# Two graph layers on eight cores: the bias rows built by TensorE, tap loads split, and the opening and middle put in a new order

## The chip, the cores and the metric

One Trainium2 chip, all eight NeuronCores of it. Each core works on two of the sixteen graphs, and no core sends anything to another. The metric is the device time of the slowest core in microseconds; the median of several executions counts.

## The reference

For each graph, x is 512 nodes by 128 features and adj is 512 by 512 of zeros and ones. Two layers follow each other, each ending in a layer norm over the features.

```python
# layer 0, a gated message layer
h      = relu(bn1(conv1d(x^T, w1)))                     # one tap
x_conv = relu(bn2(conv1d(h, w2, 17 taps)) + x^T)^T
s      = x @ w_se.T + b_se                              # three columns
A      = exp(-(|s_n|^2 + |s_m|^2 - 2 s_n.s_m)) * adj
x_nmp  = A @ relu(x @ w_msg.T + b_msg)
gi, gh = [x_conv, x_nmp] @ w_ih.T + b_ih, x @ w_hh.T + b_hh
r, z   = sigmoid(gi_r + gh_r), sigmoid(gi_z + gh_z)
n      = tanh(gi_n + r * gh_n)
x      = layernorm(x + (1 - z) * n + z * x)
# layer 1, graph attention
v      = x @ W.T + bW
e      = leaky(v @ wai + (v @ waj)^T + biases), only where adj > 0
x      = layernorm(x + softmax(e, with a sink) @ v)
```

## The kernel before

A graph's features lie on the 128 partitions and its 512 nodes along the free axis. Every engine has a list of steps written out by hand, and runs them strictly in that order; semaphores join the lists. So the order in a list decides what waits behind what.

Opening. SyncE issues the loads on its queue in the order x of graph 0, `first` (the weights of conv1 and of the messages), eight near taps in one transfer, nine far taps in one, x of graph 1, then adjacency and the rest. ScalarE's queue carries `cols` and `rows`; `rows` is the bias row repeated for 128 partitions in the host's memory. TensorE runs six matmuls on zeros (`start_warm`, L1317), then `conv1(0)` (L1334), four message chunks (L1345), four more matmuls on zeros, and `conv2_shared_plain(0)` (L1360).

The 17-tap convolution is computed for even and odd nodes apart, from three parts of half the length. One part, the shared one, uses the sum of a tap of even and a tap of odd position, and `sum_taps` on VectorE (L1001) forms these sums: 0 to 3 from the near taps, 4 to 7 from the far ones. The other two parts (`conv2_even`, nine taps, and `conv2_odd`, eight) take weights and data split in a high and a low half, so that each tap is three matmuls (L1145 to L1147).

Distances. The three columns s become rows of U and V: ten small steps on GpSimd (`distance_columns`, L334 to L353), `uv_turn` on TensorE (L1172), two copies by ScalarE (L568, L485), one matmul for each of four chunks (`distances`, L1184), `exp_dist` on ScalarE (L492), `mask_AT` on VectorE (L889), and for chunk 1 of graph 1 on GpSimd (L391). `aggregate` (L1247) sums the messages.

Gates. `rz_sums` brings x and the aggregate into the r and z gates (L1231), and `conv_rz` the convolution (L1238). The r gate is `tr` (L523), the z gate `tz` (L531), then `tz3` (L539), the n gate `nn` (L546). GpSimd forms `x_part` from `tz3` (`x_times`, L363), VectorE subtracts (`y_sum`, L813), and `y_turn` on TensorE (L1257) transposes y. TensorE's list after the convolution of graph 0 is aggregate, message, turn_W, hidden gate, rz_sums, uv_turn(1), conv_rz, two distances, n_sum, conv_n, two distances, nine shared taps of graph 1, y_turn(0). Two masks that stand in the lists need the adjacency of graph 1, the transfer issued last: `edge_mask(1, 1)` on GpSimd before `distance_columns(1)`, and `edge_mask(1, 0)` and `(1, 2)` on VectorE before `messages(1, 1)`.

## Time and profile before

| | |
|---|---|
| median of 3 runs | 85.4 us (85.06 to 85.91) |
| the profiled execution | 85.5 us |
| its span, slowest core (core 0) | 83.7 us |
| spans of all cores | 82.3 to 83.7 us |
| TensorE busy | 72.7 us (87%), 404 matmuls |
| VectorE, ScalarE, GpSimd busy | 51.7, 47.4, 32.8 us |
| DMA | 7.37 MB, all loads before 29 us |
| GB/s moved in slices 4 to 9 of 40 (about 6 to 19 us) | 231, 297, 358, 263, 229, 329 |

The span is what lies between the first and the last instruction of a core; 1.8 us of the execution lie outside it. Busy time of TensorE is modelled, and matmuls overlap, so starts are compared here, not sums of durations. A timeline row gives the start, the busy time, the engine, the line, the operation with its tiles, how many instructions were merged, and in brackets the idle time before it and what ended it.

### The profile page before, as it was taken

To read this page: it belongs to the slowest core of one execution; us is meant where nothing else is said; L and a number is where in the kernel's file an instruction comes from. 1 tells how busy PE (TensorE), PEld (TensorE's weight loads), DVE (VectorE), ACT (ScalarE), POOL (GpSimd) and SP (SyncE) were. 2 spreads that over 40 slices of the span, in tenths; PEclk is the share of its full clock that TensorE was granted. 3 is DMA by queue.
4 is the path that set the end of the run, shared out by engine and by line. 5 is a ranking of instruction groups with operands and counts; after the bars stand their busy time and mean duration, and the time that the engine had idled before them with its cause. 6 is when DMAs were issued, how large, how long until landed. Compare 5 with 4: busy or idle time off the path is not lost. (4 is left out here: it accounts for less than half of the span.)

```text
span 83.7 us, 1440 instructions; the slowest of 8 cores (82.3 to 83.7 us)
## 1 busy us (share of the span) xinstructions
PE 72.7 (87%) x404; PEld 54.4 (65%) x405; DVE 51.7 (62%) x171; ACT 47.4 (57%) x94; POOL 32.8 (39%) x64
## 2 busy tenths in 40 slices
PE   4859999989999997999999999999969889599700
PEld 1127687876884752444999946999849778387600
DVE  1000996499989590044886894081399796929980
ACT  2604794055480851588503578951994999799400
POOL 5160899997038198009205100000331623040460
PEclk9999999999999999999999999999999999999995
DMA  0979999899994000000000000000000000000124
GB/s 9 264 159 231 297 358 263 229 329 347 293 289 162 12 4 0 4 0 0 4 8 0 0 0 0 0 0 0 0 0 0 0 8 4 0 0 0 36 89 125
DMA packets 4647, 7.37 MB, mean 88 GB/s; under 512 B 416, under 2 KB 1952, under 8 KB 4640
## 3 DMA queue, kind: packets, MB, share of 16 engines
q1 hardware_dynamic: 4352, 7.15, 29.4%
q10 hardware_dynamic: 288, 0.14, 0.6%
q8 instruction: 3, 0.05, 0.2%
q14 instruction: 4, 0.03, 0.1%
HBM read 6.76 MB, written 0.52 MB: 87 GB/s over the span
## 5 line engine op out<-in xcount | busy, mean ns | idle before, releaser
L1145 PE MATMUL bank<-hh,wh 128*128 128x256 f32 x43 | 13.2, 308 | 0.0
L1147 PE MATMUL bank<-hh,wl 128*128 128x256 f32 x43 | 12.1, 281 | 0.0
L1146 PE MATMUL bank<-hl,wh 128*128 128x256 f32 x43 | 12.1, 281 | 0.0
L1308 PE MATMUL bank<-z,attention_space 128*128 128x128 f32 x64 | 8.2, 280 | 1.2 <-ACT attention_space L579 1.1
L1145 PEld LDWEIGHTS bank<-hh,wh 128*128 128x128 f32 x43 | 8.1, 189 | 1.5 <-issue 1.5
L1308 PEld LDWEIGHTS bank<-z,attention_space 128*128 128x128 f32 x64 | 7.6, 191 | 1.9 <-ACT attention_space L579 1.3
L363 POOL TENSOR_TENSOR x_part<-tz,xT 128x256 f32<-128x256 f32 (+1 forms) x3 | 2.8, 924 | 14.8 <-ACT tz L539 14.8
L1146 PEld LDWEIGHTS bank<-hl,wh 128*128 128x128 f32 x43 | 8.1, 189 | 0.2 <-issue 0.2
L1147 PEld LDWEIGHTS bank<-hh,wl 128*128 128x128 f32 x43 | 8.1, 189 | 0.0
L1247 PE MATMUL bank<-AT,msg 128*128 128x512 f32 x16 | 7.2, 592 | 0.0
L613 ACT ACTIVATE attention_space<-attention_space,z_att 128x512 f32<-128x512 f32 x8 | 5.7, 719 | 1.4 <-DVE amin L985 1.3
L1001 DVE TENSOR_TENSOR attention_space<-attention_space 128x512 f32<-128x512 f32 x2 | 1.7, 858 | 7.1 <-DMA attention_space<-weights_dram 7.1
L1317 PE MATMUL bank<-blank 128*128 128x512 bf16 x12 | 4.8, 546 | 1.5 <-DVE blank L710 1.2
L787 DVE SCALAR_TENSOR_TENSOR q<-tr,ghb 128x256 f32<-128x256 f32 (+1 forms) x3 | 1.5, 512 | 7.3 <-ACT tr L523 7.3
L410 POOL TENSOR_TENSOR rstd<-var_eps,half_power 128x1 f32<-128x1 f32 (+1 forms) x5 | 3.3, 675 | 6.9 <-DVE var_eps L945 6.9
L492 ACT ACTIVATE E<-bank 128x512 f32<-128x512 f32 x8 | 4.4, 593 | 2.5 <-PE bank L1184 2.5
L561 ACT ACTIVATE attention_space<-attention_space,neg_max 128x512 f32<-128x512 f32 x8 | 5.7, 713 | 0.2 <-issue 0.2
L373 POOL TENSOR_TENSOR rstd<-var_eps,half_power 128x2 f32<-128x2 f32 (+1 forms) x3 | 2.8, 930 | 6.8 <-DVE var_eps L832 6.7
L985 DVE CUSTOM_DVE_ANT_0 attention_space<-adj_in,bank 128x512 f32<-128x512 f32 x8 | 5.3, 679 | 0.2
L889 DVE TENSOR_TENSOR AT<-E,adjT 128x512 f32<-128x512 f32 x7 | 4.7, 689 | 0.4 <-ACT E L492 0.3
L1295 PE MATMUL bank<-ident,attention_space 128*128 128x128 f32 x32 | 4.6, 277 | 0.2
L1247 PEld LDWEIGHTS bank<-AT,msg 128*128 128x128 f32 x16 | 2.9, 190 | 2.9 <-issue 2.9
(142 smaller groups left out, 178.7 us busy)
## 6 DMA issues: line engine op xcount, KB each, us to landing
adjT<-adjT_dram SPq DMA_DIRECT2D x2, 1024.0 KB, 14.4
adj_in<-adj_dram SPq DMA_DIRECT2D x2, 1024.0 KB, 16.9
attention_space<-weights_dram SPq DMA_DIRECT2D x1, 576.0 KB, 8.0
xT<-xT_dram SPq DMA_DIRECT2D x2, 256.0 KB, 5.9
attention_space<-weights_dram SPq DMA_DIRECT2D x1, 512.0 KB, 6.7
gate_w<-weights_dram SPq DMA_DIRECT2D x1, 384.0 KB, 12.0
out_dram<-out_sb SPq DMA_DIRECT2D x1, 256.0 KB, 2.3
attention_space<-weights_dram SPq DMA_DIRECT2D x1, 192.0 KB, 11.7
```

Source lines behind the costliest of these rows:

```text
L492: act.activation(E[:, c % 2, :], (B_A, B_B)[c % 2][:], ACT.Exp).then_inc(s["E_done"], 1)
L561: act.activation(scores[:, c, :], scores[:, c, :], ACT.Exp, bias=neg_max[:, c:c + 1], accum_out=row_sum[:, c:c + 1]).then_inc(s["p_done"], 1)
L613: act.activation(scores[:, c, :], ajm[:, c, :], ACT.Prelu, bias=z_att[:, c, AI:AI + 1], scale=-1.0, alpha=ALPHA).then_inc(s["e_done"], 1)
L889: dve.tensor_tensor(AT[:, c, :], E[:, c % 2, :], adjT[:, g, c, :], ALU.mult).then_inc(s[f"AT_done{c}"], 1)
L985: dve.tensor_tensor_reduce(out=ajm[:, c, :], in0=no_edge[:, g, c, :], in1=AJ_BANK[g][:], scale=1.0, scalar=3.0e38, op0=ALU.add, op1=ALU.mi ...
L1145: pe.matmul(out, w[0], r[0], start=start, stop=False)
L1146: pe.matmul(out, w[0], r[1], start=False, stop=False)
L1147: return pe.matmul(out, w[1], r[0], start=False, stop=stop)
L1247: last = pe.matmul(B_A[:], msg[:, c, :], AT[:, c, :], start=c == 0, stop=c == C - 1)
L1295: last = pe.transpose(chunk(P_BANK[g][c], m), scores[:, c, m * P:(m + 1) * P], ident[:])
L1308: last = pe.matmul(chunk(OUT_BANK[g][c], c), pT[:, c, m * P:(m + 1) * P], z[:, g, m, :], start=m == 0, stop=m == C - 1)
L1317: pe.matmul(bank[:], blank[:, 0:P], blank[:], start=True, stop=True)
```

## The change

- `rows` is no longer loaded for 128 partitions. One row of 262 numbers is loaded, and `rows_everywhere` on TensorE multiplies it with a column of ones; `rows_out` on ScalarE copies it out ahead of `h_out(0)`. What waited for the load of `rows` now waits for that copy.
- `first` moves from SyncE's queue to ScalarE's, between `cols` and the row. `start_warm` has eight matmuls, not six.
- The near taps come in two transfers of four, ordered so that each can be summed by itself; the sums are formed as 0 and 1, 2 and 3, 4 to 7. The far sum stands ahead of the low halves on VectorE.
- On TensorE `uv_turn(0)` stands ahead of all taps of `conv2_even(0)`, and the four distances at other places between the taps. `message(1, 1)` stands ahead of `aggregate(0)`.
- The gates take x first, then the convolution, then the aggregate (`rz_hidden`, `conv_rz`, `rz_messages`), and `uv_turn(1)` and both n matmuls come behind them. The last two distances of graph 1 stand among and behind the shared taps.
- ScalarE: `h_out(1)` earlier, `z_gate(0)` directly behind `r_gate(0)`, `exp_dist(1, 1)` behind `n_gate(0)`.
- GpSimd: `distance_columns(1)` ahead of `edge_mask(1, 1)`. VectorE: `messages(1, 1)`, `h_odd_low(1)` and others ahead of the edge masks of graph 1.

The diff, with unchanged lines, declarations and the renamed waits left out:

```diff
@@ -95,6 +95,7 @@
...
         gru_half = sb("gru_half", [P, 3])
+        row, ones = sb("row", [1, AUG + D + 2]), sb("ones", [1, P])
         rows = sb("rows", [P, AUG + D + 2])
@@ -176,21 +177,24 @@
...
         def tap_even(a):
-            return a if a < NEAR else FAR + a - NEAR
+            return 4 * (a // 2) + a % 2 if a < NEAR else FAR + a - NEAR
         def tap_odd(a):
-            return NEAR + a if a < NEAR else FAR + EVEN - NEAR + a - NEAR
+            return 4 * (a // 2) + 2 + a % 2 if a < NEAR else FAR + EVEN - NEAR + a - NEAR
+
+        SUMMED = ((0, 2), (2, 4), (4, ODD))
...
         first_loaded, W_loaded = sem("first_loaded"), sem("W_loaded")
-        cols_loaded, rows_loaded = sem("cols_loaded"), sem("rows_loaded")
+        cols_loaded, row_loaded = sem("cols_loaded"), sem("row_loaded")
+        ones_set, rows_mm, rows_ready = sem("ones_set"), sem("rows_mm"), sem("rows_ready")
         x_loaded = [sem(f"x_loaded{g}") for g in range(G)]
...
         adjT_loaded = [sem(f"adjT_loaded{g}") for g in range(G)]
-        taps_loaded, gates_loaded = [sem(f"taps_loaded{k}") for k in range(2)], sem("gates_loaded")
+        taps_loaded, gates_loaded = [sem(f"taps_loaded{k}") for k in range(3)], sem("gates_loaded")
         hidden_loaded = sem("hidden_loaded")
@@ -240,9 +244,9 @@
...
             sp.dma_start(xT[:, 0, :], xT_dram[0]).then_inc(x_loaded[0], 16)
-            sp.dma_start(first[:, 0:FIRST - 1], w_dram[:, 0:FIRST - 1]).then_inc(first_loaded, 16)
-            sp.dma_start(raw_w[:, 0:FAR, :], taps[:, 0:FAR, :]).then_inc(taps_loaded[0], 16)
-            sp.dma_start(raw_w[:, FAR:HH, :], taps[:, FAR:HH, :]).then_inc(taps_loaded[1], 16)
+            sp.dma_start(raw_w[:, 0:NEAR, :], taps[:, 0:NEAR, :]).then_inc(taps_loaded[0], 16)
+            sp.dma_start(raw_w[:, NEAR:FAR, :], taps[:, NEAR:FAR, :]).then_inc(taps_loaded[1], 16)
+            sp.dma_start(raw_w[:, FAR:HH, :], taps[:, FAR:HH, :]).then_inc(taps_loaded[2], 16)
             sp.dma_start(xT[:, 1, :], xT_dram[1]).then_inc(x_loaded[1], 16)
@@ -420,8 +424,8 @@
             fold_gate_biases()
             h_difference(1)
             weights_low("hh")
+            distance_columns(1)
             edge_mask(1, 1)
-            distance_columns(1)
             mask_AT(1, 1)
             x_times(0)
             norm_scale(0)
@@ -442,12 +446,13 @@
...
                 if name == "sums":
-                    act.wait_ge(taps_summed[0], 1)
-                    act.wait_ge(taps_summed[1], 1)
+                    for part in taps_summed:
+                        act.wait_ge(part, 1)
                 elif name == "hh":
...
                 else:
-                    act.wait_ge(taps_loaded[name == "far"], 16)
+                    for part in (taps_loaded[2:] if name == "far" else taps_loaded[:2]):
+                        act.wait_ge(part, 16)
                 act.activation(wh[:, RANGE[name], :], raw_of(name), ACT.Copy).then_inc(high[name], 1)
@@ -602,7 +607,13 @@
...
                 act.dma_start(cols[:], cols_dram).then_inc(cols_loaded, 16)
-                act.dma_start(rows[:], rows_dram).then_inc(rows_loaded, 16)
+                act.dma_start(first[:, 0:FIRST - 1], w_dram[:, 0:FIRST - 1]).then_inc(first_loaded, 16)
+                act.dma_start(row[:], rows_dram).then_inc(row_loaded, 16)
+
+            def rows_out():
+
+                act.wait_ge(rows_mm, 1)
+                act.activation(rows[:], B_C[:, 0:AUG + D + 2], ACT.Copy).then_inc(rows_ready, 1)
@@ -625,6 +636,7 @@
...
             x_high(0)
+            rows_out()
             h_out(0)
@@ -636,25 +648,25 @@
             U_out(0)
             exp_dist(0, 0)
             exp_dist(0, 1)
+            h_out(1)
             exp_dist(0, 2)
             exp_dist(0, 3)
             weights_high("hh")
-            h_out(1)
             h_odd_high(1)
             conv_relu(0)
             h_difference_high(1)
             aggregate_out(0)
+            message_relu(1)
             W_out()
             hidden_n(0)
-            message_relu(1)
             U_out(1)
             V_out(1)
             r_gate(0)
+            z_gate(0)
             exp_dist(1, 0)
-            exp_dist(1, 1)
-            z_gate(0)
             z_gate_3(0)
             n_gate(0)
+            exp_dist(1, 1)
             exp_dist(1, 2)
             exp_dist(1, 3)
             hidden_n(1)
@@ -708,6 +720,7 @@
...
                 dve.memset(blank[:], 0.0).then_inc(blank_set, 1)
+                dve.memset(ones[:], 1.0).then_inc(ones_set, 1)
                 dve.memset(first[:, FIRST - 1:FIRST], 0.0).then_inc(pad_zeroed, 1)
@@ -989,52 +1002,53 @@
             def negate_aj():
                 dve.wait_ge(cols_loaded, 16)
-                dve.wait_ge(rows_loaded, 16)
+                dve.wait_ge(rows_ready, 1)
                 dve.tensor_scalar(att_w[:, AJ:AJ + 1], att_w[:, AJ:AJ + 1], -1.0, None, ALU.mult).then_inc(aj_negated, 1)
                 dve.tensor_scalar(att_b[:, AJ:AJ + 1], att_b[:, AJ:AJ + 1], -1.0, None, ALU.mult).then_inc(aj_negated, 1)
             def sum_taps(k):
                 dve.wait_ge(taps_loaded[k], 16)
-                at = slice(NEAR * k, NEAR * k + NEAR)
-                even, odd = tap_even(NEAR * k), tap_odd(NEAR * k)
-                dve.tensor_tensor(raw_sums[:, at, :], raw_w[:, even:even + NEAR, :], raw_w[:, odd:odd + NEAR, :],
+                begin, end = SUMMED[k]
+                even, odd, n = tap_even(begin), tap_odd(begin), end - begin
+                dve.tensor_tensor(raw_sums[:, begin:end, :], raw_w[:, even:even + n, :], raw_w[:, odd:odd + n, :],
                                   ALU.add).then_inc(taps_summed[k], 1)
             setup()
             sum_taps(0)
             messages(0, 0)
             messages(0, 1)
+            sum_taps(1)
+            sum_taps(2)
+            h_difference_low(0)
             weights_low("near")
-            sum_taps(1)
-            h_difference_low(0)
             weights_low("far")
             negate_aj()
             messages(1, 0)
             shift_x(0)
-            x_low(1)
+            shared_sum(0)
             mask_AT(0, 0)
             mask_AT(0, 1)
-            shared_sum(0)
+            centre_W()
             mask_AT(0, 2)
+            mask_AT(0, 3)
             shift_x(1)
             edge_mask(0, 3)
-            mask_AT(0, 3)
             edge_mask(0, 2)
+            conv_sum_up(0)
+            h_odd_low(1)
+            messages(1, 1)
             edge_mask(0, 0)
             edge_mask(0, 1)
-            centre_W()
-            conv_sum_up(0)
-            h_odd_low(1)
+            h_difference_low(1)
+            x_low(1)
+            fold_att_const()
             edge_mask(1, 0)
             edge_mask(1, 2)
-            h_difference_low(1)
-            messages(1, 1)
-            fold_att_const()
             edge_mask(1, 3)
             n_hidden(0)
+            n_sum(0)
             mask_AT(1, 0)
-            n_sum(0)
             n_times(0)
             y_sum(0)
             mask_AT(1, 2)
@@ -1215,28 +1229,37 @@
...
-            def rz_sums(k, gates):
-
+            def rz_hidden(k, gates):
...
                 pe.wait_ge(split["hh"], 1)
-                pe.wait_ge(gates_loaded, 16)
-                pe.wait_ge(s["xn_done"], g + 1)
+                pe.wait_ge(s[f"xl_done{g}"], 1)
                 for a in gates:
...
                     three(RZ[k][a], weight(HH + a), [p[:, at] for p in x_parts(g)], a == 0 or g < G - 1, False)
-                    pe.matmul(RZ[k][a], gate_w[:, IH_MSG + a, :], xn[:, at], start=False, stop=False)
+
+            def rz_messages(k, gates):
+
+                g, at = PARTS[k][0], nodes(k)
+                pe.wait_ge(gates_loaded, 16)
+                pe.wait_ge(s["xn_done"], g + 1)
+                for a in gates:
+                    last = pe.matmul(RZ[k][a], gate_w[:, IH_MSG + a, :], xn[:, at], start=False, stop=g < G - 1)
+                if g < G - 1:
+                    last.then_inc(s["rz_mm"], 1)
...
                 g, at = PARTS[k][0], nodes(k)
+                pe.wait_ge(gates_loaded, 16)
                 pe.wait_ge(s["xc_done"], g + 1)
                 for a in (0, 1):
-                    last = pe.matmul(RZ[k][a], gate_w[:, IH_CONV + a, :], xc[:, at], start=False, stop=a > 0 or g < G - 1)
-                last.then_inc(s["rz_mm"], 1)
+                    last = pe.matmul(RZ[k][a], gate_w[:, IH_CONV + a, :], xc[:, at], start=False, stop=g == G - 1 and a > 0)
+                if g == G - 1:
+                    last.then_inc(s["rz_mm"], 1)
@@ -1318,7 +1341,13 @@
...
                 pe.wait_ge(blank_set, 1)
-                warm_up(B_HN, 6)
+                warm_up(B_HN, 8)
+
+            def rows_everywhere():
+
+                pe.wait_ge(ones_set, 1)
+                pe.wait_ge(row_loaded, 16)
+                pe.matmul(B_C[:, 0:AUG + D + 2], ones[:], row[:], start=True, stop=True).then_inc(rows_mm, 1)
@@ -1331,6 +1360,8 @@
...
                 pe.wait_ge(x_loaded[g], 16)
+                if g:
+                    pe.wait_ge(rows_ready, 1)
                 pe.matmul(CONV1_BANK[g][:], first[:, 0:D], xT[:, g, :], start=True, stop=True).then_inc(s["conv1_mm"], 1)
@@ -1355,10 +1386,11 @@
...
                 pe.wait_ge(h_zeroed, 2)
-                for a in range(ODD):
-                    pe.wait_ge(taps_summed[a >= NEAR], 1)
-                    pe.matmul(B_Z[:, 0:HALF], raw_sums[:, a, :], odd_h(a), start=a == 0, stop=False)
-                pe.wait_ge(taps_loaded[1], 16)
+                for part, (begin, end) in enumerate(SUMMED):
+                    pe.wait_ge(taps_summed[part], 1)
+                    for a in range(begin, end):
+                        pe.matmul(B_Z[:, 0:HALF], raw_sums[:, a, :], odd_h(a), start=a == 0, stop=False)
+                pe.wait_ge(taps_loaded[2], 16)
                 last = pe.matmul(B_Z[:, 0:HALF], raw_w[:, tap_even(ODD), :], odd_h(ODD), start=False, stop=True)
@@ -1401,34 +1434,32 @@
             conv2_shared_plain(0)
             conv1(1)
             message(1, 0)
-            conv2_even(0, 0, 3)
             uv_turn(0)
-            conv2_even(0, 3, 6)
+            conv2_even(0, 0, 4)
             distances(0, 0)
             distances(0, 1)
-            conv2_even(0, 6, EVEN)
+            conv2_even(0, 4, 8)
             distances(0, 2)
-            conv2_odd(0, 0, 3)
+            conv2_even(0, 8, EVEN)
+            conv2_odd(0, 0, 2)
             distances(0, 3)
-            conv2_odd(0, 3, 6)
-            conv2_odd(0, 6, ODD)
+            conv2_odd(0, 2, ODD)
+            message(1, 1)
             aggregate(0)
-            message(1, 1)
             turn_W()
             hidden_gate(0)
-            rz_sums(0, (0,))
-            rz_sums(0, (1,))
+            rz_hidden(0, (0, 1))
+            conv_rz(0)
+            rz_messages(0, (0, 1))
             uv_turn(1)
-            conv_rz(0)
+            n_sum(0)
+            conv_n(0)
             distances(1, 0)
             distances(1, 1)
-            n_sum(0)
-            conv_n(0)
+            conv2_shared(1, 0, 6)
             distances(1, 2)
+            conv2_shared(1, 6, EVEN)
             distances(1, 3)
-            conv2_shared(1, 0, 3)
-            conv2_shared(1, 3, 6)
-            conv2_shared(1, 6, EVEN)
             y_turn(0)
             conv2_even(1, 0, 3)
             hidden_gate(1)
@@ -1440,8 +1471,10 @@
...
             conv2_odd(1, 6, ODD)
-            rz_sums(2, (0, 1))
-            rz_sums(1, (0, 1))
+            rz_hidden(2, (0, 1))
+            rz_messages(2, (0, 1))
+            rz_hidden(1, (0, 1))
+            rz_messages(1, (0, 1))
             conv_rz(1)
@@ -1486,7 +1519,7 @@
...
         [np.asarray(L0_gnn_conv1_w)[:, :, 0].T, np.asarray(L0_gnn_w_msg).T, np.asarray(L0_gnn_w_se).T,
-         taps[:, 0:8:2].reshape(D, -1), taps[:, 1:8:2].reshape(D, -1), taps[:, 8::2].reshape(D, -1),
+         taps[:, [0, 2, 1, 3, 4, 6, 5, 7]].reshape(D, -1), taps[:, 8::2].reshape(D, -1),
          taps[:, 9::2].reshape(D, -1), np.asarray(L0_gnn_w_hh).T,
@@ -1496,7 +1529,7 @@
...
                                                     L1_gnn_baj, L1_gnn_bai)])
-    rows = np.broadcast_to(rows, (D, rows.size))
+    rows = rows[None]
```

## Rows read from the trace of the kernel before

**Rows 1.** All cores: span and mean granted clock of TensorE.
```profile
core 0: 83.7 us, clock 0.986
...
core 2: 82.3 us, clock 1.000
```

**Rows 2.** Timeline of TensorE, core 0, opening: start, duration, line, count.
```profile
1.17 2.74 PE L1317 MATMUL bank<-blank 128*128 128x512 bf16 x6 [1.17 <-DVE blank L710]
5.21 2.07 PE L1334 MATMUL bank<-xT,first 128*128 128x512 f32 x2 [1.30 <-DMA first<-weights_dram]
...
8.84 1.47 PE L1317 MATMUL bank<-blank 128*128 128x512 bf16 x4
10.14 3.80 PE L1360 MATMUL bank<-h,attention_space 128*128 128x256 f32 x16
...
16.62 0.60 PE L1172 MATMUL bank<-ident,uv 128*48 128x128 f32 x4
```

**Rows 3.** Timeline of core 2, the same opening: TensorE and VectorE.
```profile
4.42 1.13 PE L1334 MATMUL bank<-xT,first 128*128 128x512 f32 x2 [0.50 <-DMA first<-weights_dram]
...
10.50 0.69 DVE L1001 TENSOR_TENSOR attention_space<-attention_space 128x512 f32<-128x512 f32 x1
...
11.25 2.08 PE L1360 MATMUL bank<-h,attention_space 128*128 128x256 f32 x8 [0.35 <-DVE attention_space L1001]
...
14.48 0.61 PE L1345 MATMUL bank<-first,xT 128*128 128x132 f32 x4
```

**Rows 4.** DMA issues of core 0: KB each, us from issue to landing.
```profile
rows<-rows_dram ACTq DMA_DIRECT2D x1, 131.0 KB, 4.3
first<-weights_dram SPq DMA_DIRECT2D x1, 129.5 KB, 4.0
```

**Rows 5.** Timeline of GpSimd, core 0: distance columns of graph 0.
```profile
10.15 1.06 POOL L334 CAST uv<-msg_raw 128x24 fp32r<-128x24 f32 x1 [0.35 <-DVE msg_raw L754]
...
15.04 0.24 POOL L353 TENSOR_SCALAR uv<-uv 128x8 f32<-128x8 f32 x1
```

**Rows 6.** Timeline of TensorE, core 0, middle.
```profile
22.56 0.38 PE L1145 MATMUL bank<-hh,wh 128*128 128x256 f32 x1
...
24.43 3.60 PE L1247 MATMUL bank<-AT,msg 128*128 128x512 f32 x8
...
33.57 0.60 PE L1172 MATMUL bank<-ident,uv 128*48 128x128 f32 x4 [0.62 <-issue]
34.01 1.88 PE L1238 MATMUL bank<-xc,gate_w 128*128 128x512 f32 x4
...
42.36 0.60 PE L1257 MATMUL bank<-ident,y 128*128 128x128 f32 x4
```

**Rows 7.** Timeline of ScalarE, core 0, middle.
```profile
34.21 0.59 ACT L568 ACTIVATE U<-bank 16x512 fp32r<-16x512 f32 x1 [2.55 <-PE bank L1172]
...
35.93 0.69 ACT L523 ACTIVATE tr<-bank,gru_half 128x512 f32<-128x512 f32 x1 [0.52 <-PE bank L1238]
36.51 1.08 ACT L492 ACTIVATE E<-bank 128x512 f32<-128x512 f32 x2
...
38.20 0.72 ACT L539 ACTIVATE tz<-tz,three_col 128x512 f32<-128x512 f32 x1
39.29 0.73 ACT L546 ACTIVATE nn<-q,cols 128x512 f32<-128x512 f32 x1 [0.37 <-DVE q L796]
```

**Rows 8.** Timeline of core 0, middle: GpSimd and VectorE.
```profile
37.67 1.40 POOL L391 TENSOR_TENSOR AT<-E,adjT 128x512 f32<-128x512 f32 x1 [4.20 <-ACT E L492]
...
39.04 1.28 POOL L363 TENSOR_TENSOR x_part<-tz,xT 128x512 f32<-128x512 f32 x1
...
40.91 0.69 DVE L813 TENSOR_TENSOR y<-x_part,nn 128x512 f32<-128x512 f32 x1
```

**Rows 9.** Timeline of TensorE, core 2, middle.
```profile
23.81 3.60 PE L1247 MATMUL bank<-AT,msg 128*128 128x512 f32 x8
...
40.89 0.60 PE L1257 MATMUL bank<-ident,y 128*128 128x128 f32 x4
```

More of the change, by code:

```diff
@@ L202, in resnorm_kernel @@
         bn_ready, gru_ready = sem("bn_ready"), sem("gru_ready")
-        taps_summed = [sem(f"taps_summed{k}") for k in range(2)]
+        taps_summed = [sem(f"taps_summed{k}") for k in range(3)]
         high = {name: sem(f"high_{name}") for name in RANGE}
@@ L400, in z_biased @@
                 pool.wait_ge(s["z_scaled_done"], k)
-                pool.wait_ge(rows_loaded, 16)
+                pool.wait_ge(rows_ready, 1)
                 pool.tensor_tensor(z[:, g, cs, :], z[:, g, cs, :],
@@ L920, in z_rows @@
                 dve.wait_ge(s["rstd_done"], k + 1)
-                dve.wait_ge(rows_loaded, 16)
+                dve.wait_ge(rows_ready, 1)
                 for c in chunks(k):
@@ L991, in negate_aj @@
                 dve.wait_ge(cols_loaded, 16)
-                dve.wait_ge(rows_loaded, 16)
+                dve.wait_ge(rows_ready, 1)
                 dve.tensor_scalar(att_w[:, AJ:AJ + 1], att_w[:, AJ:AJ + 1], -1.0, None, ALU.mult).then_inc(aj_negated, 1)
@@ L1396, in _ @@
             start_warm()
+            rows_everywhere()
             conv1(0)
```

## The prediction

> **What bounds the kernel now.** I read the spans of all cores first, then TensorE's timeline, then what its long waits hang on. Core 0 is the slowest at 83.7 us and core 2 the fastest at 82.3 [rows 1]. TensorE is issued to almost without a gap from about 10 us to 42 us: the opening runs straight into the convolution, and in the middle the only idle time that core 0 shows is 0.62 us ahead of `uv_turn(1)` [rows 2, 6]. So the middle costs what TensorE's own work costs, plus every wait that the order puts in it. Behind `y_turn(0)` nothing of the kernel changes much: core 0 takes 83.7 - 42.36 = 41.3 us from there to its end, core 2 takes 82.3 - 40.89 = 41.4 us [rows 1, 6, 9]. I therefore predict the start of `y_turn(0)` on the slowest core, add 41.35, and add the 1.8 us that the profiled execution (85.5 us) has outside its span. That execution is 0.1 above the median of 85.4, and I leave the difference alone.
>
> Three stretches make up that start: T, the start of `uv_turn(0)` (16.62 on core 0); from there to `aggregate(0)` (24.43, so 7.81); from there to `y_turn(0)` (42.36, so 17.93, and 17.08 on core 2) [rows 2, 6, 9].
>
> **The opening.** The cores begin in two ways. On core 2 `conv1(0)` takes 1.13 us, on core 0 2.07 us for the same two matmuls [rows 2, 3]: 2.4 and 1.2 GHz, though the granted clock of both openings is reported as full. Three of eight cores (2, 3, 4) are at the higher level by then, five are not. On core 0 the six matmuls on zeros run at the lower level (2.74 us), and the rise comes about 9.5 us, inside the second set of four, which takes 1.30 to the next start (at the lower level it would be 1.7, at the higher 0.87).
>
> What the change does on a core that begins slowly: `first` takes the place that `rows` had, second on ScalarE's queue with the same issue time. That load took 4.3 us to land where `first` took 4.0 [rows 4], so I expect `first` 0.3 later, 0 to 0.6, and the row close behind it. `rows_everywhere` is one more f32 matmul of 262 columns; `conv1(0)` has 512 in about 1.9, so this is 0.95 at the lower level, 0.45 at the higher. Together +1.25, of which about half is won back because more of the opening then lies behind the rise of the clock: +0.65. From 10.14 core 0 goes without a pause through the shared part, `conv1(1)` and `message(1, 0)` to about 15.5 (16.62 less three taps of 0.37). That gives 15.5 + 0.65 = 16.1. GpSimd must be ready too: the ten distance steps took 15.28 - 10.15 = 5.1 us beside a busy VectorE [rows 5], and start about 0.5 later with the messages, so they are done at 15.7, just under it. The copy `rows_out` (0.4, an estimate from 0.59 for 512 columns of U in rows 7) hides under `conv1(0)`; the extra issue on ScalarE's queue hides before x lands.
>
> On a core that begins fast, TensorE instead waits for the far sum: it stood 0.35 us for it on core 2, where the sum began at 10.50 and the second half of the shared part at 11.25 [rows 3]. The load ahead of the far taps shrinks by the 131 KB of `rows`, some 0.4 us, an estimate from the 229 to 358 GB/s of the profile's table. That start becomes 10.85, and `message(1, 0)` ends at 14.85 - 0.4 = 14.4; with the later landings of other cores 14.4 to 14.8. The far sum's earlier place on VectorE is worth nothing there, since it began at the landing already, and nothing on the slow cores, where TensorE arrives later than the sum.
>
> Two more matmuls on zeros fill 0.85 us of the 1.3 us gap ahead of `conv1(0)` [rows 2], so more cores should begin fast. The Trainium skill (TensorE: Matmul & The Clock Gate, Part 1) has the engine start at the lower level and sustained matmul activity lift it; by that rule all eight could begin fast, which is a rival below. By the rows I expect at least one of the eight to rise only during the messages: T = 15.6, with 14.6 (all fast) and 16.1 (as slow as now) as bounds.
>
> On queues the Trainium skill says (DMA: Bandwidth & Descriptors, Issuing engines are not separate DMA queues) that loads of different issuers run on the same 16 DMA engines and interleave. By that moving `first` to another queue gains nothing, and the two rows agree, 4.3 against 4.0.
>
> **The convolution of graph 0.** `uv_turn(0)` now waits ahead of all 17 taps, not behind three: +3 x 0.37 = +1.1 (five taps take 24.43 - 22.56 = 1.87, so 0.37 each) [rows 6]. The copies of V and U hide behind four taps, not three: -0.35. So 7.81 + 0.75 = 8.55. `message(1, 1)` ahead of `aggregate(0)` costs nothing by itself, it only changes places. `h_out(1)` between the exponentials fills ScalarE's idle time.
>
> **From `aggregate(0)` to `y_turn(0)`.** For TensorE alone this is 17.1 (core 2; 17.93 on core 0 holds the 0.62 wait). That wait comes from the adjacency of graph 1, behind which GpSimd and VectorE stood; the new order removes it: with the messages at about +2.2 us and 2.4 to 5.1 us for the steps, they are done by +7.3, and `uv_turn(1)` is due at about +10.1 (33.57 - 24.43 - 0.62 = 8.5, plus 1.7 for `conv_rz` in front of it, less 0.1). Worth -0.6 on core 0, nothing on core 2.
>
> But y itself comes later, by ScalarE and GpSimd. Follow their lists from +10.1. U's copy starts 0.64 behind `uv_turn` [rows 6, 7]: +10.75. U and V 0.6 each, +11.95; `r_gate` and `z_gate` 0.65 each, +13.25; `exp_dist(1, 0)` 0.54, +13.8; `tz3` 0.7, +14.5; `n_gate` 0.7, +15.2; and only now `exp_dist(1, 1)`, +15.75 [durations from rows 7]. On GpSimd `mask_AT(1, 1)` stands ahead of `x_times(0)` and needs just that exponential: 1.40, then `x_times` 1.28, then `y_sum` on VectorE 0.69 [rows 8]: +19.15. Before, the exponential stood ahead of the z gate, the mask ended as `tz3` did, and `x_part` was ready in time: y was complete at 41.6, and TensorE came for it at 42.36. Now TensorE arrives at +17.1, or +17.4 as its shared taps also wait for the z gate, and stands for 1.7 us at `y_turn(0)`. Behind it, in TensorE's list, is everything of graph 1's convolution; VectorE stands at `y_sum` meanwhile, with the masks and norm steps behind that. I take 19.1, bounds 17.4 (y in time after all) and 19.6.
>
> **The sum.** 15.6 + 8.55 + 19.1 = 43.25, against 42.36. Plus 41.35 is a span of 84.6, plus 1.8 is **86.4 us**: 1.0 later than now. In terms against core 0: opening -1.0, place of the taps +0.75, adjacency wait -0.6, wait for y +1.7, rounding +0.05.
>
> **Rivals.**
> 1. All eight cores begin fast. For it: three do already, and the gap shrinks. Against it: even the work from 5.21 on did not raise core 0 for four microseconds. T = 14.6, so 85.4, no change (84.9 to 85.8). Chance 0.20.
> 2. Faster than before: y is not late. This turns on one place, GpSimd's list: if x_part is ready within 17.4 of `aggregate(0)`, because the n gate and the exponential come 1.7 us sooner than my chain has them, the whole order pays. With T from 14.6 to 15.6 that is 83.7 to 84.7; I write 84.0. For it: GpSimd is idle when the exponential comes, and VectorE has its n sum ready 0.4 us before my n gate starts, so the chain is ScalarE's list alone; if `r_gate` gets through before the two copies of U and V, it is 1.2 us shorter. Against it: the list has the copies first, and all its durations are measured. Chance 0.20.
> 3. The change does not do what it says in the opening: `first` on ScalarE's queue shares its turn with the near taps and lands 1 us later still, and every core waits. It decides once `first` lands later than 6 us. Then T = 16.6 and 87.4. Chance 0.10.
> The forecast, with T from 15.2 to 16.1, spans 86.0 to 86.9 and has 0.50.
>
> **From cases to numbers.** What a measurement of this kernel can tell from no change is about 1%, so below 84.5 is faster and above 86.25 slower. The forecast case puts two thirds of its chance above 86.25, rival 3 all of it: slower 0.42. Rival 1 and the rest of the forecast make no change, 0.39 with a little of rival 2; faster is 0.19. The range, 84.2 to 87.2, leaves out the quicker half of rival 2 and the slower half of rival 3. The forecast case alone: 85.9 to 86.9.
>
> **What would show it.** In the trace after: `uv_turn(0)` on the slowest core at 15.6; `aggregate(0)` 8.5 behind it; no idle ahead of `uv_turn(1)`; GpSimd's `mask_AT(1, 1)` waiting for E until about +15.8 and `x_times` right behind it; an idle time of TensorE of 1.5 to 2 us ahead of `y_turn(0)`, released by y; 41.4 us from there to the end. The prediction is wrong if that idle time is under half a microsecond, or if T is under 14.4 on all cores. A GpSimd slowed by VectorE at `mask_AT(1, 1)` would make it worse. The Trainium skill (SBUF — State Buffer, Who interferes with whom) has a VectorE instruction with two SBUF inputs and a GpSimd one that reads SBUF blocking each other; `n_times` falls on that mask, and by the rule the later one would wait for the other, up to 0.8 us.

## The result, and the profile after

The changed kernel takes **89.3 us** (median of 4 runs, 88.75 to 89.91) against 85.4: a ratio of 1.0475, 95% interval 1.0416 to 1.0533. It is slower by 3.9 us where 1.0 was forecast, and outside the range. Ratios and intervals, here and below, but not medians, leave out runs in a slower state (two of e2's five, one of e9's twelve, at 94.15 us, and three of the 22 of the kernel before beside e9 to e11). The profiled execution, 89.9 us, has these spans:

```profile
core 0: 83.3 us, clock 0.995
core 1: 88.1 us, clock 0.949
core 2: 83.1 us, clock 1.000
core 3: 85.8 us, clock 0.964
core 4: 87.8 us, clock 0.952
core 5: 83.4 us, clock 1.000
core 6: 86.9 us, clock 0.986
core 7: 86.5 us, clock 0.987
```

Before, they lay within 1.4 us of each other [rows 1]; now they lie 5 us apart. Cores 0, 2 and 5 are where the cores of before are, so most of the loss is no fixed price of the new order. The same three stretches as in the prediction show where it lies (starts on TensorE, us):

| | before, core 0 | forecast | after, core 0 | after, core 1 | after, core 4 |
|---|---|---|---|---|---|
| T, `uv_turn(0)` | 16.62 | 15.6 | 14.48 | 19.27 | 17.43 |
| to `aggregate(0)` | 7.81 | 8.55 | 9.07 | 9.09 | 9.09 |
| to `y_turn(0)` | 17.93 | 19.1 | 18.32 | 18.31 | 18.31 |
| to the end | 41.3 | 41.35 | 41.4 | 41.4 | 42.96 |

Two cells hold nearly all of the error: T on core 1, and the end on core 4.

**The opening.** TensorE on core 1, then on core 0 (start, duration, line, count, and in brackets the idle time ahead and what ended it):

```profile
1.17 3.31 PE L1340 MATMUL bank<-blank 128*128 128x512 bf16 x8 [1.17 <-DVE blank L722]
7.24 0.99 PE L1350 MATMUL bank<-row,ones 1*128 1x262 f32 x2 [2.77 <-DMA row<-rows_dram]
8.17 2.07 PE L1365 MATMUL bank<-xT,first 128*128 128x512 f32 x2
...
13.50 4.17 PE L1392 MATMUL bank<-h,attention_space 128*128 128x256 f32 x16
...
19.27 0.60 PE L1186 MATMUL bank<-ident,uv 128*48 128x128 f32 x4
```
```profile
5.10 0.67 PE L1350 MATMUL bank<-row,ones 1*128 1x262 f32 x2 [0.68 <-DMA row<-rows_dram]
5.84 1.12 PE L1365 MATMUL bank<-xT,first 128*128 128x512 f32 x2
...
8.57 3.79 PE L1392 MATMUL bank<-h,attention_space 128*128 128x256 f32 x16
...
14.48 0.60 PE L1186 MATMUL bank<-ident,uv 128*48 128x128 f32 x4 [0.35 <-issue]
```

These answer to [rows 2, 3]. Core 1 stands 2.77 us for the row, core 0 0.68. The row is 1 KB, but it is issued behind `first` on ScalarE's queue, and both are late on core 1: the row ends its wait at 7.24, and `first` lands about 7.8. (On core 4 the row is there at 5.05, and `first` alone is what `conv1(0)` waits for, until 7.71.) `first` among the DMA issues (KB, us from issue to landing), core 1:

```profile
first<-weights_dram ACTq DMA_DIRECT2D x1, 129.5 KB, 6.6
```

Over cores 0 to 7 it is 4.6, 6.6, 4.5, 6.0, 6.5, 4.4, 5.7 and 4.0 us; before, on SyncE's queue, it was 3.2 to 4.2. T is 14.1 to 14.6 on cores 0, 2 and 5, 17.0 to 19.3 on the others. On core 1 the late load is about half of the difference, and the clock the other half. Core 7 has `first` in 4.0 but begins at the lower level (2.08 us for `conv1(0)`) and has 17.67. On core 1 it is 5.33 us from `conv1(0)` to `conv2_shared_plain(0)`, on core 0 2.73, and two stretches of TensorE on core 1 (us; busy time and count of its matmuls; granted clock, DMA share, GB/s) show the lower level until past 14 us, behind the long wait:

```profile
4.50:7.50 3.00, 0.26 (x1) 0.99 0.90 193
7.50:14.50 7.00, 7.00 (x19) 0.51 0.96 291
```

**The middle.** TensorE, ScalarE, GpSimd and VectorE of core 0, which answer to [rows 6 to 8]:

```profile
23.10 0.61 PE L1376 MATMUL bank<-first,xT 128*128 128x132 f32 x4
23.55 3.60 PE L1270 MATMUL bank<-AT,msg 128*128 128x512 f32 x8
...
33.08 0.60 PE L1186 MATMUL bank<-ident,uv 128*48 128x128 f32 x4
...
41.87 0.66 PE L1280 MATMUL bank<-ident,y 128*128 128x128 f32 x4 [1.04 <-DVE y L826]
```
```profile
33.72 0.59 ACT L573 ACTIVATE U<-bank 16x512 fp32r<-16x512 f32 x1 [4.58 <-PE bank L1186]
...
37.19 0.73 ACT L551 ACTIVATE nn<-q,cols 128x512 f32<-128x512 f32 x1
37.81 0.60 ACT L497 ACTIVATE E<-bank 128x512 f32<-128x512 f32 x1
```
```profile
38.49 1.29 POOL L395 TENSOR_TENSOR AT<-E,adjT 128x512 f32<-128x512 f32 x1 [7.03 <-ACT E L497]
39.75 1.27 POOL L367 TENSOR_TENSOR x_part<-tz,xT 128x512 f32<-128x512 f32 x1
```
```profile
37.95 0.69 DVE L815 SCALAR_TENSOR_TENSOR nn<-tz,nn 128x512 f32<-128x512 f32 x1 [0.27 <-ACT nn L551]
41.12 0.69 DVE L826 TENSOR_TENSOR y<-x_part,nn 128x512 f32<-128x512 f32 x1 [2.48 <-POOL x_part L367]
```

Here the picture is the forecast's: no idle time ahead of `uv_turn(1)`, the exponential behind the n gate, mask and `x_part` one after the other, and TensorE standing at `y_turn(0)` until y is there. It stands 1.03 or 1.04 us, on all eight cores, not 1.7. The slowdown at the mask that the prediction's last sentences feared did not come: `n_times` (L815) took 0.69 and the mask 1.29.

**Behind `y_turn(0)`** the cores differ, and the forecast had nothing for that. Stretches of core 4 (us; busy time and count of TensorE's matmuls, its weight loads, VectorE, ScalarE and GpSimd; granted clock, DMA share, GB/s):

```profile
44.00:48.00 4.00, 3.16 (x15) 3.07 (x16) 3.84 (x13) 0.43 (x1) 0.39 (x1) 0.64 0.02 4
48.00:52.00 4.00, 4.00 (x33) 3.86 (x32) 1.80 (x10) 2.19 (x5) 1.00 (x1) 0.93 0.00 0
```

In the four microseconds in which the wait for y falls, the granted clock of TensorE averages 0.64, and 15 matmuls get done; core 1 gets 21 in the same four, at 1.00, its own wait included. From `y_turn(0)` to the end core 4 takes 42.96 us, all others 41.4 to 41.6.

### The profile page after: what moved, and what is told of

Its sections match the earlier page's. It is cut to its first block and busy times, and to the rows that moved or that the text cites. A ratio compares the mean times of both kernels' runs of the same rounds, so it can differ in the third digit from the quotient of the medians.

```text
span 88.1 us, 1456 instructions; the slowest of 8 cores (83.1 to 88.1 us)
## 1 busy us (share of the span) xinstructions
PE 75.4 (86%) x409; PEld 55.9 (63%) x409; DVE 50.1 (57%) x173; ACT 47.6 (54%) x95; POOL 32.7 (37%) x64
## 2 busy tenths in 40 slices
DMA packets 4649, 7.24 MB, mean 82 GB/s; under 512 B 417, under 2 KB 1826, under 8 KB 4642
## 5 line engine op out<-in xcount | busy, mean ns | idle before, releaser
L367 POOL TENSOR_TENSOR x_part<-tz,xT 128x256 f32<-128x256 f32 (+1 forms) x3 | 2.8, 920 | 14.6 <-ACT tz L544 14.6
L1340 PE MATMUL bank<-blank 128*128 128x512 bf16 x15 | 6.0, 560 | 1.2 <-DVE blank L722 1.2
L767 DVE TENSOR_TENSOR msg_raw<-bank,rows 128x264 f32<-128x264 f32 x4 | 1.7, 430 | 6.7 <-PE bank L1376 6.7
L1014 DVE TENSOR_TENSOR attention_space<-attention_space 128x256 f32<-128x256 f32 (+1 forms) x3 | 1.4, 510 | 6.1 <-DMA attention_space<-weights_dram 6.1
```

What stands on the lines that cost most here:

```text
L1340: pe.matmul(bank[:], blank[:, 0:P], blank[:], start=True, stop=True)
```

## The experiments

Three causes stood to be told apart: the late loads, the late y, and the clock. Each kernel was compared with the one before, run on the same chip: e1 to e4 on one chip (median of the kernel before 85.57), e5 to e8 on another (85.56), e9 to e11 on that one again, later (85.38).

| kernel | median us | ratio (95%) |
|---|---|---|
| e1 after, `first` on SyncE | 87.79 | 1.0256 (1.0192 to 1.0319) |
| e2 after, x_part first | 88.48 | 1.0313 (1.0220 to 1.0406) |
| e3 before, new middle only | 87.29 | 1.024 (1.014 to 1.034) |
| e4 e1 and e2 together | 86.09 | 1.0070 (1.0036 to 1.0104) |
| e5 before, `first` on ScalarE | 88.33 | 1.0341 (1.0275 to 1.0407) |
| e6 after, near taps whole | 90.7 | 1.0612 (1.0550 to 1.0673) |
| e7 e1, wait for y filled | 86.7 | 1.0131 (1.0080 to 1.0181) |
| e8 before, messages of graph 1 sooner | 85.05 | 0.9943 (0.9911 to 0.9976) |
| e9 e8 with split taps | 85.15 | 0.9974 (0.9947 to 1.0000) |
| e10 e5, taps held back | 87.16 | 1.0199 (1.0122 to 1.0275) |
| e11 e9 with the row by TensorE | 85.07 | 0.9988 (0.9956 to 1.0019) |

**e1. `first` back on SyncE's queue.**

```diff
             sp.dma_start(xT[:, 0, :], xT_dram[0]).then_inc(x_loaded[0], 16)
+            sp.dma_start(first[:, 0:FIRST - 1], w_dram[:, 0:FIRST - 1]).then_inc(first_loaded, 16)
-                act.dma_start(first[:, 0:FIRST - 1], w_dram[:, 0:FIRST - 1]).then_inc(first_loaded, 16)
```

> The changed kernel with one part undone: first goes back to SyncE's queue, second behind x of graph 0; cols and the row stay on ScalarE's queue. Theory A, that the loss is the late landing of first and the row (conv1 of graph 0 started at 7.71 and 8.17 us on the two slowest cores of the changed kernel, 4.4 to 5.4 before): conv1 starts by 5.9 on all cores, uv_turn(0) by 16.1, and the time falls from 89.3 to 86 to 87 us. Rival B, that the extra f32 matmul and the lower clock level cost it whatever the queue: conv1 earlier, but the time stays above 88.

Measured: `first` lands in 3.0 to 3.6 us on every core, `conv1(0)` starts at 4.98 to 5.87, T is 14.2 to 16.0. The time, 87.79, lies between what the two theories had: the opening is repaired, and what decides now is the longer stretch behind `y_turn(0)`. Four cores of the profiled run have it (42.9 to 43.0 us, the others 41.4 to 41.6), and in all four runs the slowest core is one whose mean clock is 0.971 or less. On core 4 and on core 2, both with 1.04 us of idle time that ends near 42.1:

```profile
42.08 1.12 PE L1280 MATMUL bank<-ident,y 128*128 128x128 f32 x4 [1.04 <-DVE y L826]
...
45.87 1.05 PE L1292 MATMUL bank<-z_w,y 128*128 128x130 f32 x8
```
```profile
42.17 0.66 PE L1280 MATMUL bank<-ident,y 128*128 128x128 f32 x4 [1.04 <-DVE y L826]
...
44.44 1.05 PE L1292 MATMUL bank<-z_w,y 128*128 128x130 f32 x8
```

The same list takes 3.79 us from `y_turn(0)` to the z product on core 4 and 2.27 on core 2. The stretches say why: the granted clock of core 4 halves at the wait and comes back between 45 and 46.

```profile
42.00:43.00 1.00, 0.92 (x5) 0.92 (x6) 1.00 (x3) 0.00 (x0) 0.00 (x0) 0.52 0.00 0
43.00:44.00 1.00, 1.00 (x6) 1.00 (x6) 1.00 (x5) 0.00 (x0) 0.00 (x0) 0.50 0.06 16
44.00:46.00 2.00, 2.00 (x11) 1.81 (x10) 1.31 (x7) 0.00 (x0) 1.10 (x1) 0.63 0.00 0
```

**e2. x_part ahead of the mask** on GpSimd, in the changed kernel.

```diff
-            mask_AT(1, 1)
             x_times(0)
+            mask_AT(1, 1)
```

> The changed kernel with GpSimd's list changed at one place: x_times(0) ahead of mask_AT(1, 1). Theory A, that TensorE's idle time of 1.04 us ahead of y_turn(0) is only the wait for x_part: it vanishes on every core and the time falls by 0.8 to 1.2, to about 88.3. Rival B, that another step (the n gate or the exponentials of graph 1) is as late: the idle time shrinks by less than half and the time falls by under 0.4, or the later mask makes aggregate(1) or hidden_gate(1) wait.

Measured: the wait at `y_turn(0)` goes from 1.04 to 0.30 us, 17.58 us from `aggregate(0)`, and the profiled run has 41.4 to 41.5 us behind it on all cores. GpSimd and VectorE of core 0 show why 0.30 stays:

```profile
39.84 1.43 POOL L367 TENSOR_TENSOR x_part<-tz,xT 128x512 f32<-128x512 f32 x1 [5.93 <-ACT tz L544]
41.24 1.74 POOL L395 TENSOR_TENSOR AT<-E,adjT 128x512 f32<-128x512 f32 x1
```
```profile
40.40 1.42 DVE L815 SCALAR_TENSOR_TENSOR nn<-tz,nn 128x512 f32<-128x512 f32 x1 [0.27 <-ACT nn L551]
41.86 1.66 DVE L826 TENSOR_TENSOR y<-x_part,nn 128x512 f32<-128x512 f32 x1
```

Both instructions of VectorE take 0.69 in the changed kernel. Beside GpSimd's they take 1.42 and 1.66, and each ends 0.5 to 0.6 behind the end of the GpSimd instruction that it met; GpSimd's mask, issued while the first of them was still under way, takes 1.74 and not 1.29. The Trainium skill (SBUF — State Buffer, Who interferes with whom) has just this pair block each other, by issue order; the trace agrees, with 0.73 and 0.97 us lost. What the swap should have given whole, it gave by seven tenths, and the time, 88.48, fell by the lower end of what theory A had.

**e3. The new middle on the old opening.** Every order from `uv_turn(0)` on as changed (lists of all four engines, `rz_hidden` and `rz_messages` for `rz_sums`), the opening as before.

```diff
-            conv2_even(0, 0, 3)
             uv_turn(0)
-            conv2_even(0, 3, 6)
+            conv2_even(0, 0, 4)
...
-            rz_sums(0, (0,))
-            rz_sums(0, (1,))
-            uv_turn(1)
+            rz_hidden(0, (0, 1))
             conv_rz(0)
+            rz_messages(0, (0, 1))
+            uv_turn(1)
```

> The kernel before with the middle of the change alone: all orders from the messages of graph 1 on, the opening's loads, sums and matmuls as before. Theory A, that the opening holds the loss and the middle costs only a little: 85.4 to 86.3 us (uv_turn(0) at 15.5, y_turn(0) 27.4 later, 41.4 to the end, 1.8 outside). Rival B, that the middle holds half or more of the 3.9 us: 87.3 or more.

Measured: 9.05 to `aggregate(0)`, 18.32 to `y_turn(0)` with 1.02 of idle, 41.4 to 41.5 to the end except on core 1, which has 43.0 and the longest span (85.5, clock 0.970; the others 83.9 to 84.7). So the middle alone costs 2.4%, which is rival B's side and not the small price of theory A. Part of that is the clock again: in three of four runs the slowest core is one with a mean clock of 0.975 or less. The fourth run is as slow (87.1) without such a core at its end; no trace shows why.

**e4. Both edits**, e1's and e2's.

> Both edits of the two kernels above on the changed kernel: first on SyncE's queue, x_times(0) ahead of mask_AT(1, 1). Theory A, the two losses add: 85.0 to 86.0 us, about 1 below the first of these. Rival B: as the first of these, within 0.3, if the wait for y is taken over by another wait.

Measured: 86.09, T 14.4 to 16.25, 0.30 idle, no core with the longer tail in the profiled run, and none of the 80 cores of ten runs with a mean clock of 0.975 or less. These two edits take back 85% of the loss (4.75% to 0.70%). The time is just above theory A's range, and 0.5 us stay. The trace has two places for them, and no run tells them apart: idle time of 0.30 at `y_turn(0)` and of 0.3 ahead of the first shared tap, which waits for the z gate; and the opening, where `first` is there by 4.9 us but `conv1(0)` starts at 5.87 on six of eight cores, behind eight matmuls on zeros and the row's (4.4 to 5.4 in the kernel before).

**e5. `first` moved alone**, in the kernel before: second on ScalarE's queue, `rows` behind it.

```diff
-            sp.dma_start(first[:, 0:FIRST - 1], w_dram[:, 0:FIRST - 1]).then_inc(first_loaded, 16)
                 act.dma_start(cols[:], cols_dram).then_inc(cols_loaded, 16)
+                act.dma_start(first[:, 0:FIRST - 1], w_dram[:, 0:FIRST - 1]).then_inc(first_loaded, 16)
                 act.dma_start(rows[:], rows_dram).then_inc(rows_loaded, 16)
```

> The kernel before with one edit: the load of `first` leaves SyncE's queue and goes second on ScalarE's (columns, first, rows). Theory A (the queue and its place make `first` late, whatever else changed): as in the changed kernel, `first` lands 5 us or more after its issue on several cores, first convolutions start up to 7 us or later, and the time is 86.5 to 88. Theory B (it is the single bias row behind `first`, or the taps in smaller transfers beside it, that makes both late): `first` lands as before, 3.2 to 4.3 us after its issue, the first convolution starts 4.4 to 5.9, and the time stays within 0.5 us of the kernel before.

**e10. The same with the taps held back** until `first` is there.

```diff
+            sp.wait_ge(first_loaded, 16)
             sp.dma_start(raw_w[:, 0:FAR, :], taps[:, 0:FAR, :]).then_inc(taps_loaded[0], 16)
```

> The kernel e5 (before, with `first` second on ScalarE's queue; it landed 6.7 to 7.0 us after its issue) with SyncE made to wait until `first` has landed before it issues any tap, and all its later loads with them. Theory A (a load on one queue shares the DMA engines with what the other queue has outstanding; on SyncE's own queue it went ahead of the taps, on ScalarE's it moves beside 1.1 MB of them): with nothing but x beside it, `first` lands 3.0 to 3.6 us after its issue and the first convolution starts before 5.5. Theory B (ScalarE's queue itself, or the second place on it, is slow): 5 us or more again. The time is about 88 either way, since the taps then start 3 us later.

The two rows that decide, DMA issues of core 0, first in e5, then in e10:

```profile
rows<-rows_dram ACTq DMA_DIRECT2D x1, 131.0 KB, 10.1
first<-weights_dram ACTq DMA_DIRECT2D x1, 129.5 KB, 7.0
```
```profile
rows<-rows_dram ACTq DMA_DIRECT2D x1, 131.0 KB, 4.0
first<-weights_dram ACTq DMA_DIRECT2D x1, 129.5 KB, 3.0
```

Same queue, same place in it, same bytes: 6.4 to 7.5 us beside the taps, 2.9 to 3.2 without them, over all cores. Between 3.3 and 7.7 us of e5's core 0, while `first` moves, SyncE's queue moves 0.71 MB and ScalarE's 0.16. In e5 `conv1(0)` starts at 7.6 to 8.7 at the lower clock level on every core, and 2.8 us are lost with this one move (88.33 less 85.56), more than theory A's range had. e10's own time says little, since its taps start late; its landings do: the queue is not slow, what moves beside it is.

**e6. The near taps in one transfer again**, in the changed kernel.

```diff
-            sp.dma_start(raw_w[:, 0:NEAR, :], taps[:, 0:NEAR, :]).then_inc(taps_loaded[0], 16)
-            sp.dma_start(raw_w[:, NEAR:FAR, :], taps[:, NEAR:FAR, :]).then_inc(taps_loaded[1], 16)
+            sp.dma_start(raw_w[:, 0:FAR, :], taps[:, 0:FAR, :]).then_inc(taps_loaded[0], 16)
...
```

> The changed kernel with the near taps in one transfer again instead of two. Theory A (`first` is late because of ScalarE's queue, the split has no part in it): `first` still lands 4 to 6.6 us after its issue, time 88.5 to 89.8. Theory B (the split near taps, moved in more and smaller packets, hold `first` and the bias row up): `first` lands by 4.5 us on every core, the first convolution starts before 6, and the time falls to 87.5 or less.

Measured: `first` lands after 5.6 to 7.2 us (median 6.95) instead of 4.0 to 6.6 (median 5.15), and the time rises to 90.7. Theory B is out, and theory A holds only in part: `first` is late on ScalarE's queue with or without the split, but the split does have a part, as it had been holding the damage down. The Trainium skill (DMA: Bandwidth & Descriptors, Queues, rings and completion order) says that each DMA engine takes turns between its queues, a packet at a time. A row of the whole transfer has 4 KB for each partition, one of the halves 2 KB, one of `first` 1 KB, so by the rule `first` waits longer at each turn behind the whole one; the landings, 6.95 against 5.15, agree. That it goes by packets was not measured by itself.

**e7. The wait for y filled with work**, on e1.

```diff
-                pe.wait_ge(s["y_done"], k + 1)
                 if g < G - 1:
                     pe.wait_ge(s["msg_raw_done"], 2 * G)
+                    warm_up(Y_BANK[k], 4)
+                pe.wait_ge(s["y_done"], k + 1)
```

> The changed kernel with `first` on SyncE's queue (87.79 us measured, with 1.04 us of idle at y_turn(0) and 42.9 to 43.0 us from there to the end on four cores, 41.4 on the others), and four matmuls on zeros of 512 columns into y_turn's own bank ahead of its wait for y, so that TensorE works through about 0.85 of the 1.04 us. The start of y_turn(0) itself doesn't move. Theory A (the idle lets the granted clock fall on some cores, and the time lost behind it is the clock's): 41.4 to 41.5 from y_turn(0) to the end on all eight cores, slowest span about 84.9, time 86.3 to 86.8. Theory B (the longer tail of those cores has another cause, a load or a wait): 42.9 to 43.0 on several cores again, time 87.5 or more.

Core 4, TensorE and one of its stretches:

```profile
41.93 1.04 PE L1341 MATMUL bank<-blank 128*128 128x512 bf16 x4
43.04 0.66 PE L1281 MATMUL bank<-ident,y 128*128 128x128 f32 x4
```
```profile
43.00:44.00 1.00, 0.96 (x8) 0.97 (x9) 1.00 (x2) 0.00 (x0) 0.00 (x0) 1.00 0.00 0
```

Measured: still 18.32 us from `aggregate(0)` to `y_turn(0)`, now with 0.07 us of idle time; the clock stays at 1.00; 41.4 to 41.5 to the end on all eight cores; 86.7, 1.25% below e1 (each against the kernel before on its own chip). y comes no sooner, so what was won is the clock's. In the profiled run of e1 the four cores with the fall have mean clocks of 0.968 to 0.970, the other four 0.993 or more, so a mean clock of 0.975 or less is taken as its sign. Over all runs it stands on 15 of 32 cores in e1 and on none of 32 in e7. (Kernels with a late `first` are not counted that way, since their openings lower the mean too: e5 has 5 such cores of 32 without any wait at `y_turn(0)`.)

**e8. Messages of graph 1 ahead of its late adjacency**, in the kernel before: the one part of the new middle that the forecast had as a gain.

```diff
+            distance_columns(1)
             edge_mask(1, 1)
-            distance_columns(1)
...
+            h_difference_low(1)
+            messages(1, 1)
             edge_mask(1, 0)
             edge_mask(1, 2)
-            h_difference_low(1)
-            messages(1, 1)
```

> The kernel before with two steps of the changed order alone: GpSimd takes distance_columns(1) ahead of edge_mask(1, 1), and VectorE takes h_difference_low(1) and messages(1, 1) ahead of its first two edge masks of graph 1, so that neither waits for the late adjacency of graph 1. Theory A (that load, late by different amounts, is what made uv_turn(1) wait 0.62 us on the slowest core, and nothing else needs the old order): that wait is gone, 17.1 us from aggregate(0) to y_turn(0) on every core and no idle at y_turn(0), time 84.7 to 85.2, 0.3 to 0.7 below the kernel before. Theory B (the edge masks, now 0.8 to 1.1 us later, hold up the later masks and with them y): idle of 0.2 to 0.8 at y_turn(0), time 85.4 or more.

Measured: 85.05 against 85.56 on the same chip, **faster than both kernels**, by 0.6% against the one before, interval all below 1: theory A. `aggregate(0)` to `y_turn(0)` is 17.15 to 17.19 on all cores, and the 0.62 of [rows 6] is gone. The clock is not what makes the gain: of the kernel before, 4 of 136 cores have a mean clock of 0.975 or less, each the slowest of its run, and of e8 none of 96, but without those four runs the median of the kernel before is still 85.56.

**e9 and e11. The two parts of the opening that were left**, on e8: first the split near taps with the far sums sooner, then also the single row spread by TensorE.

```diff
-            sp.dma_start(raw_w[:, 0:FAR, :], taps[:, 0:FAR, :]).then_inc(taps_loaded[0], 16)
+            sp.dma_start(raw_w[:, 0:NEAR, :], taps[:, 0:NEAR, :]).then_inc(taps_loaded[0], 16)
+            sp.dma_start(raw_w[:, NEAR:FAR, :], taps[:, NEAR:FAR, :]).then_inc(taps_loaded[1], 16)
...
-            weights_low("near")
             sum_taps(1)
+            sum_taps(2)
             h_difference_low(0)
+            weights_low("near")
```

> The reordered kernel e8 (before, with messages of graph 1 ahead of its late adjacency; 85.05 us measured) plus the changed kernel's near taps in two transfers and its far sums ahead of the low halves of the near weights; `first`, the 128 bias rows, six warm matmuls and the middle stay as before. Theory A (the split lets the shared sum start and go on sooner, also where the clock is low): the first transfer's sum is there before the first activation is, so on cores with a fast first convolution the shared sum starts near 8.0 instead of 8.9 to 9.0, uv_turn(0) at 15.4 to 16.2, time 84.3 to 84.8. Theory B (on the slow cores the first convolution and its activation end last, not the taps, and they set the time): slow cores unchanged, time 84.9 to 85.3.

```diff
-                act.dma_start(rows[:], rows_dram).then_inc(rows_loaded, 16)
+                act.dma_start(row[:], rows_dram).then_inc(row_loaded, 16)
...
             start_warm()
+            rows_everywhere()
             conv1(0)
```

> The kernel e9 (below it in nothing but this) with the single bias row spread by TensorE: row on ScalarE's queue, a one-partition matmul of 394 columns ahead of the first convolution and a copy by ScalarE, in place of the load of 128 rows; still six warm matmuls. Theory A (as in the forecast: the matmul, 0.4 to 0.95 us, stands ahead of the first convolution on the path): first convolution 0.3 to 1.0 later, time 0.3 to 0.8 above e9. Theory B (the row is there as early as `first` and the 128 KB that are not moved let the taps land sooner): equal to e9 within 0.2, or below it.

Measured: neither moves the time; 85.15 and 85.07, ratios 0.9974 and 0.9988, both just above e8's 0.9943, with intervals that overlap its own (e8 was not run again beside them). For e9 that is theory B. In e9 the shared sum does start sooner where the first convolution is fast (7.4 to 7.9), but core 6 then stands 2.71 us for the far sum, which takes 1.78 us, not 0.69, behind a GpSimd instruction issued just ahead of it (VectorE, then GpSimd):

```profile
10.70 1.78 DVE L1005 TENSOR_TENSOR attention_space<-attention_space 128x512 f32<-128x512 f32 x1 [2.11 <-DMA attention_space<-weights_dram]
```
```profile
10.66 1.27 POOL L398 TENSOR_TENSOR xl<-xT,xh 128x512 fp32r<-128x512 f32 x1
```

In e11 the row costs TensorE a later `conv1(0)` by 0.2 us at the median core (5.06 against 4.89), and nothing in the end: theory B. (The row has 262 columns in the trace, not the 394 of the expectation.)

## Why the prediction was wrong

- **`first` on ScalarE's queue: the step that failed.** I had it land 0.3 us later, 0 to 0.6; it landed up to 3.4 later on one core (6.6 against 3.2), and T was 19.27 instead of 15.6. The price came from the load of `rows`, 4.3 us in the same place [rows 4]. But in the kernel before, what SyncE's queue moved at that time was `first` itself, a small load; with `first` gone from it, the taps come at once. I also drew the wrong thing from what the Trainium skill says (DMA: Bandwidth & Descriptors, Issuing engines are not separate DMA queues), that loads of different issuers interleave on the same engines: for a small load that stood ahead of a large one in its own queue, to interleave is to lose its precedence. e5 and e10 show it.
- **The clock in the opening: the second part of the miss in T.** The sum for a slow core had `conv1(0)` at 5.21 + 0.3 + 0.95 = 6.46 and T at 16.1, so 9.64 between them, as "about half is won back" by the rise of the clock. On core 1 they are 8.17 and 19.27, so 11.10. Of the 3.2 us by which T passes 16.1, 1.7 are a late `conv1(0)` and 1.5 the clock, which rose past 14 us where 9.5 was read from the kernel before: nothing was won back, and some was lost. Cores 6 and 7 take 10.84 and 11.07 over the same way.
- **Rival 3 named this mechanism**, one of 0.10 where e5 has it on every core, and one microsecond where it was three. Its own condition, later than 6 us, was met on cores 1 and 4 counted from the issue (6.0 on core 3), and on cores 3 and 6 too counted from the start of the span.
- **Opening otherwise.** The row's matmul was priced 0.95 and took 0.93 to the next start on core 1 (1.13 on cores 6 and 7); the eight matmuls on zeros brought three cores to the higher level by `conv1(0)`, as six had done. With `first` in time the slowest core has T = 15.8 (e7), 16.0 (e1) or 16.25 (e4), forecast 15.6 with 16.1 as its upper bound.
- **To `aggregate(0)`**, forecast 8.55, measured 9.09. Of the 0.54, 0.45 is `message(1, 1)`, which I moved ahead of `aggregate` in words and left behind it in the sum.
- **To `y_turn(0)`**, forecast 19.1 with 1.7 of idle, measured 18.31 with 1.04. Less that 0.45, the chain was 0.3 us too long: the exponential ended at +14.86 (forecast 15.75, or 15.3 less the message), mask, `x_part` and y took 1.29, 1.27 and 0.69 as priced. TensorE in turn came to its wait 0.3 later than priced (17.28 behind `aggregate(0)`; 17.4 less the message is 16.95), so 1.04 was left of 1.7. Both stretches together: 27.65 forecast, 27.40 measured, and that they come so near is partly luck, as misses of +0.54 and -0.79 cancel. Rival 2, y not late, did not happen.
- **From there to the end: a term left out.** I took 41.35 for granted on every core because nothing behind changes. But a wait that stands still is not the same as one that does not exist: 1.04 us of idle time let the clock fall on some cores, and that costs them 1.5 us.
- In sum: e7, the changed kernel without the late load and without the fall of the clock, takes 86.7 us, against a forecast of 86.4. The forecast's mechanism is worth that 1.3%; the clock behind `y_turn(0)` adds 1.25% (e1 less e7), the queue 2.2% (after less e1), with what the clock took in the opening behind the late load. Rival 1, no change, needed all cores to begin fast, and even e4, with the wait cut down as well, is 0.7% above the kernel before. Neither sign by which the prediction was to be known as wrong came up (an idle time under half a microsecond, T under 14.4 on all cores): both looked for a kernel faster than forecast.

What stays open: why the clock falls on some cores and not on others with the same wait. The two cores of e1 shown above differ by 0.09 us in where the wait ends, and core 7 of e1 has the fall with a wait that ends at 41.63. Nor is it known why e3, with a wait of 1.02, has the sign of the fall on 4 of 32 cores where e1 has it on 15.

## What to carry to other kernels

A small load that everything waits for belongs ahead of the large ones in the same queue; on a second queue it shares the engines with them, and the landing time of another load in that place says nothing once what moves beside it changes. Price a new wait of TensorE not by its length alone: where it runs dense work on both sides, add the chance that the clock falls, look at the clock in the stretch behind, and if the wait can't go, fill it with matmuls on zeros into the bank that is written next. And when a large reorder loses, try its parts alone: one of them, e8, was the gain.

## What the runs showed of the hardware

- 1.04 us without a matmul, in dense work at the full clock, was followed on 15 of 32 cores (e1) by a granted clock of 0.50 for some 3.4 us, 1.5 us lost, and 1.02 us on 4 of 32 (e3). 0.30 us was not, on 80 cores (e4), nor 1.04 us filled with matmuls on zeros, on 32 (e7).
- `first`, 129.5 KB: 3.0 us (median of the cores, e10) on ScalarE's queue with x and the small loads beside it but no taps, 5.15 beside near taps in transfers of 256 KB (the changed kernel), 6.8 (e5) and 6.95 (e6) beside one of 512 KB.
- A VectorE instruction with two SBUF inputs of 0.69 us takes 1.42 to 1.78 when it meets a GpSimd one that reads SBUF (e2, e9).
